# A decoder's self attention and last cross attention as one pipeline, with the experts in the same block

## The chip, the cores and the metric

The kernel runs on one core of a Trainium2 chip. The metric is the device time of one execution in microseconds (us), the median of several runs. Engines are named as in the profile: PE is TensorE, PEld its weight loads, DVE is VectorE, ACT is ScalarE, POOL is GpSimd, and SP is SyncE, which here only issues transfers.

## The reference

Two decoder layers with a residual stream `x` of 128 sequences of 64 tokens, width 128, in float32:

```
x = x + linear_attention(layernorm(x))                    # layer 0
x = x + cross_attention(layernorm(x), ctx)                # layer 0, 16 heads of 8
x = x + bit_ffn(layernorm(x))                             # layer 0
x = x + self_attention(layernorm(x))                      # layer 1, 16 heads of 8, low-rank terms
x = x + masked_cross_attention(layernorm(x), ctx, mask)   # layer 1
x = x + experts(layernorm(x))                             # layer 1
```

In the two attentions at issue each token's query is scored against the 64 keys of its sequence, a softmax follows (with masked keys at -1e9 in the second one), and the weighted values go through an output matrix. The experts take the most probable of eight per token, `y = (silu(h @ a_e) * (h @ g_e)) @ w2_e`, and scale it by that probability.

## The kernel before

`x` stays on chip as 64 tiles of 128 tokens (two sequences each). The layer runs as phases; each is a block in which every engine has its own instruction stream, and the streams are ordered by semaphores alone. After each phase comes `end_phase` (L80): a barrier over all engines, clearing of the semaphores, a second barrier. The trace puts the linear attention before 147 us, the first cross attention between 165 and 541, the bit-quantized feed-forward up to 795, the self attention (names `sa_`) up to 1159, the masked and routed cross attention (`xa_`) up to 1586, and the experts (`exp_`) from 1595 to the end.

`softmax_attention` (L585) serves all three softmax attentions. It is software-pipelined by hand: body `t` of an engine works on several tiles at once, for instance statistics and normalization for tile t+6 (DVE L387, L392; POOL L399 and on), transposes for t+5 (PE), projections and key masks for t+4 (PE L1025 to L1027, ACT L919, L923, POOL L870 into `km`), scores for t+3 (PE L998, with the mask bias by L991), and for t+1 the product of weights and values (PE L1063). The output matrix (PE L1057) and residual add (DVE L763) belong to tile t. POOL adds the output bias to the residual of tile t+4 (L877). So a pipeline starts at t=-6 and is full some six bodies later.

`pipeline_ring` (L122) writes out the first bodies up to t=0, loops over the middle with four bodies per turn, and writes out the rest. In a loop, tile indices and the values that semaphores are waited for are registers; written out they are constants.

In the last cross attention (`route=True`) more is added. Normalization for the router (POOL's second group of small operations, PE L1018, L1053), and every eight tiles a group step: DVE takes the best expert of 1024 tokens, its probability, and by PE matmuls with triangular matrices each token's place in a list sorted by expert (bodies r = 3 to 6 of the group, all ordered by the semaphore `order`; the last are L812 and L813). POOL then sends each tile's 128 rows to those places in DRAM by an indirect DMA (L882, the "scatter" into `x_sorted`): it is the last item in POOL's body and concerns tile t-15. Here PE, DVE and ACT use `pipeline_groups` (L134): bodies -6 to 16 are written out, 17 to 56 loop in five turns of eight, 57 on is written out. POOL's bodies are all written out. When the last group is placed, DVE computes by 13 dependent small steps (`totals`, L825 to L840) which expert owns each of the 71 sorted tiles and at which row it starts.

`experts` (L1251) is a block of its own with its own PSUM. For tile t SP loads a row number (L1286), the 128 rows (L1288), and the owner's first weight matrix of 512 KB (L1293), three to four tiles ahead. DVE normalizes, PE transposes (L1365), multiplies for gate and up (L1373, L1377), ACT takes Silu, DVE multiplies, PE applies the second matrix (L1385), and POOL stores with an indirect DMA (L1349).

Context tiles and masks are loaded by SP in the attention's own stream: the context for tile t+5 waits until the previous one was transposed, the mask for t+4 until the previous one was turned into a bias (`mb`, on DVE).

Of the kernel before, what the change touches and what calls it, by code (L numbers as in the profile page):

```python
# [1 line left out]

# [48 lines left out]
WRING = 4  # L51
NO_TOKEN = 2.0 ** 20
# [93 lines left out]
def col(t, n=1):  # L146
    return bass.ds(t, n)
# [437 lines left out]
def softmax_attention(nc, k, tag, w, bo, bias_q, bias_k, ctx_in, mask_in, route=False):  # L585
    with ExitStack() as ctx:
# [6 lines left out]
        cross = ctx_in is not None  # L593
        masked = mask_in is not None
# [6 lines left out]
        qb = sb("qb", [P, 2])  # L601
# [40 lines left out]
        nt = k.nt  # L642
# [6 lines left out]
        def live(n):  # L649
            return not isinstance(n, int) or 0 <= n < nt  # L650

        def run(eng, body):
            if route:
                pipeline_groups(eng, nt, 6, 2 * GROUP, GROUP - 1, body)
            else:
                pipeline_ring(eng, nt, 6, lambda t, r: body(t, r, None))

        def grouped(t):
            return route and (not isinstance(t, int) or GROUP + 2 <= t)

        with nc.Block() as block:
            @block.sync
# [15 lines left out]
            def _(dve):  # L678
                if bias_q is None:
                    nc.vector.memset(qb[:, :], 0.0)  # L680
                else:
                    nc.vector.tensor_tensor(qb[:, :], qmask, bias_q.broadcast_to([P, 2]), ALU.mult)
# [29 lines left out]
                def body(t, r, g):  # L712
# [20 lines left out]
                    if live(t + 6):  # L733
                        wait(dve, s["shift"], t + 6)
                        layernorm_stats(nc, dve, k, t + 6, ln)
                        dve.wait_ge(ln["stats"], t + 7)
                    if route and live(t - 1):
                        dve.wait_ge(s["rstats"], t)
                        wait(dve, s["rxn"], t - 2)
# [12 lines left out]
                    if route and live(t - 1):  # L752
# [6 lines left out]
                    if live(t):  # L759
                        dve.wait_ge(s["biased"], t + 1)  # L760
                        dve.wait_ge(s["y_done"], t + 1)
                        xs = k.x[:, col(t), :].rearrange("p a d -> p (a d)")
                        nc.vector.tensor_tensor(xs, xs, ps_y[:, 0:D], ALU.add).then_inc(s["x_done"], 1)  # L763
                    if route and live(t):
                        dve.wait_ge(s["x_done"], t + 1)
                    if masked and live(t + 4):
                        dve.wait_ge(s["mask_in"], 32 * (t + 5))
                        wait(dve, s["s_done"], 2 * t + 8)
                        nc.vector.tensor_scalar(mb[:, :, :], mi[:, :, :], 0.0, MASKED, ALU.is_equal, ALU.mult).then_inc(s["mb"], 1)
                    if route and live(t):  # L770
# [725 lines left out]
```

## Time and profile before

| | |
|---|---|
| Median of three runs | 1814.5 us (1814.04 to 1817.04) |
| Profiled execution | own time 1816.98 us, span 1815.1 us |
| Mean granted TensorE clock | 0.957 |
| Busy shares of the span | PE 91%, PEld 75%, DVE 73%, ACT 72%, POOL 51% |
| Instructions | 50254 |
| Moved by DMA | 107.73 MB, of it 0.49 MB and 0.35 MB instructions (q8, q14) |

The profile is of one execution. Its page gives the busy share of each engine in 40 slices, and in two of the slices of the second layer PE falls to 6 tenths or less: the one around the end of the self attention (1134 to 1180 us, 6) and the one with the end of the routed cross attention (1543 to 1588 us, 4). Instructions that wait show in square brackets how long their engine was idle before and what released it. The busy share of a whole span says little here, since each phase has a limit of its own.

### The profile page before, as it was taken

Reading aid. Unit: us, or ns where it says so; the run is one execution under the profiler, and the core shown is the slowest. Engines: PE = TensorE matmul, PEld = TensorE weight load, DVE = VectorE, ACT = ScalarE, POOL = GpSimd, SP = SyncE. Lnnn points to the kernel's source line nnn. Section 1 sums busy time; section 2 is a strip of 40 time slices with the busy share of each in tenths; the row PEclk is TensorE's granted clock in tenths of the full one; section 3 lists DMA queues with packets and bytes.
Section 4 is the critical chain, followed back from the end, with each engine's and each line's share of the span. In section 5 each row is a group of like instructions: output and inputs, shape, how many; then the busy total and the mean of one; then the engine's idle time right before and its main releaser. Section 6 shows DMA issues by size and latency. Waiting matters only on the chain. (4 is left out here: it accounts for less than half of the span.)

```text
span 1815.1 us, 50254 instructions
## 1 busy us (share of the span) xinstructions
PE 1646.7 (91%) x12187; PEld 1357.3 (75%) x12188; DVE 1326.2 (73%) x4238; ACT 1308.9 (72%) x3582; POOL 917.4 (51%) x2450
## 2 busy tenths in 40 slices
PE   6996899999988999969999999699999999479997
PEld 4775788888864444438888888588888888379997
DVE  5887587878767888857878788489888888534443
ACT  6994788888867777758888888488888888322332
POOL 4551555555524333325555454256788888624443
PEclk9998799999998999979999999799999999789999
DMA  8980000000000000000000000000111111057775
GB/s 213 402 349 2 14 12 13 12 13 12 13 6 1 0 0 0 0 1 1 0 0 0 0 0 0 11 25 24 32 34 34 32 34 33 30 171 230 234 231 156
DMA packets 85175, 107.73 MB, mean 59 GB/s; under 512 B 33682, under 2 KB 62501, under 8 KB 85102
## 3 DMA queue, kind: packets, MB, share of 16 engines
q1 hardware_dynamic: 80494, 98.01, 17.2%
q0 software_dynamic: 4320, 8.53, 1.3%
q8 instruction: 30, 0.49, 0.1%
q14 instruction: 43, 0.35, 0.1%
q10 hardware_dynamic: 288, 0.34, 0.1%
HBM read 63.18 MB, written 44.12 MB: 59 GB/s over the span
## 5 line engine op out<-in xcount | busy, mean ns | idle before, releaser
L1063 PE MATMUL xa_ps_o<-xa_vb,xa_pt 128*128 128x96 f32 x2048 | 246.3, 273 | 0.0
L1063 PEld LDWEIGHTS xa_ps_o<-xa_vb,xa_pt 128*128 128x128 f32 x2048 | 239.0, 192 | 0.0
L906 ACT ACTIVATE xa_pt<-xa_ps_pt 128x512 f32<-128x512 f32 x256 | 139.2, 594 | 84.1 <-PE xa_ps_pt L980 83.9
L718 DVE TENSOR_REDUCE xa_mx<-xa_ps_s 128x8 f32<-128x512 f32 x256 | 164.9, 686 | 20.9 <-PE xa_ps_s L998 17.0
L1240 PE MATMUL ffn_ps_h<-w1t,ffn_xdt 128*128 128x512 f32 x384 | 176.8, 596 | 0.0
L870 POOL TENSOR_TENSOR xa_km<-xa_kt,const_sb 128x256 f32<-128x256 f32 x256 | 152.7, 618 | 35.1 <-ACT xa_kt L919 28.1
L724 DVE TENSOR_TENSOR xa_pr<-xa_ps_s,xa_mx 128x512 f32<-128x512 f32 x256 | 163.7, 679 | 0.2
L900 ACT ACTIVATE xa_pr<-xa_pr 128x512 f32<-128x512 f32 x256 | 147.2, 622 | 4.2 <-DVE xa_pr L724 1.4
L998 PE MATMUL xa_ps_s<-xa_km,xa_qm 64*128 64x256 f32 x1024 | 144.3, 401 | 4.0 <-POOL xa_km L870 4.0
L980 PEld LDWEIGHTS xa_ps_pt<-const_sb,xa_pr 128*128 128x128 f32 x1024 | 111.6, 143 | 41.7 <-issue 41.4
L980 PE MATMUL xa_ps_pt<-const_sb,xa_pr 128*128 128x128 f32 x1024 | 141.5, 282 | 0.0
L399 POOL TENSOR_TENSOR xa_ln_ve<-xa_ln_mv,xa_ln_eps 128x1 f32<-128x1 f32 x128 | 24.4, 190 | 231.2 <-DVE xa_ln_mv L392 221.3
L746 DVE TENSOR_TENSOR xa_on<-xa_ps_o,xa_ri 64x64 f32<-64x64 f32 x512 | 113.8, 222 | 16.1 <-DVE xa_ln_st L387 3.4
L1063 PE MATMUL sa_ps_o<-sa_vb,sa_pt 128*128 128x96 f32 x1024 | 123.2, 273 | 0.0
L1240 PEld LDWEIGHTS ffn_ps_h<-w1t,ffn_xdt 128*128 128x128 f32 x384 | 73.5, 192 | 64.4 <-issue 62.5
L1063 PEld LDWEIGHTS sa_ps_o<-sa_vb,sa_pt 128*128 128x128 f32 x1024 | 119.5, 192 | 0.1
L1326 DVE TENSOR_TENSOR exp_hg<-exp_silu,exp_ps_u 128x512 f32<-128x512 f32 x71 | 48.8, 687 | 89.5 <-ACT exp_silu L1308 69.2
L998 PEld LDWEIGHTS xa_ps_s<-xa_km,xa_qm 64*128 64x128 f32 x1024 | 98.2, 193 | 17.9 <-POOL xa_km L870 5.2
L906 ACT ACTIVATE sa_pt<-sa_ps_pt 128x512 f32<-128x512 f32 x128 | 69.6, 595 | 50.4 <-PE sa_ps_pt L980 50.3
L1303 ACT ACTIVATE exp_xt<-exp_ps_t 128x128 f32<-128x128 f32 x71 | 19.7, 278 | 117.2 <-PE exp_ps_t L1365 117.2
L923 ACT ACTIVATE xa_qm<-xa_ps_j,xa_qb,const_sb 128x128 f32<-128x128 f32 x256 | 102.8, 457 | 0.0
L870 POOL TENSOR_TENSOR sa_km<-sa_kt,const_sb 128x256 f32<-128x256 f32 x128 | 76.2, 617 | 28.3 <-ACT sa_kt L919 28.3
(288 smaller groups left out, 4715.5 us busy)
## 6 DMA issues: line engine op xcount, KB each, us to landing
exp_w1b<-in_L_ffn_w_dram SPq DMA_DIRECT2D x71, 512.0 KB, 3.5
x_sorted<-no_row SPq DMA_DIRECT2D x1, 34320.0 KB, 95.3
xa_cn<-in_ctx_dram SPq DMA_DIRECT2D x128, 64.0 KB, 1.7
exp_xg<-x_sorted SPq DMA_DIRECT2D x71, 66.0 KB, 2.5
xa_mi<-in_mask_BxSxS_ik_dram SPq DMA_DIRECT2D x128, 32.0 KB
out_dram<-exp_y,exp_token POOLq DMA_INDIRECT x71
x_sorted<-x_sb,place POOLq DMA_INDIRECT x64, 2.4
x_sb<-in_x_dram SPq DMA_DIRECT2D x1, 512.0 KB, 5.6
```

What stands on the lines that cost most here:

```text
L718: nc.vector.tensor_reduce(mx[:, 8 * hf:8 * hf + 8], scores_of(hf), axis=AX.X, op=ALU.max).then_inc(s["max_done"], 1)
L724: nc.vector.tensor_tensor(pr[(r + 3) % 2][:, 512 * hf:512 * hf + 512].rearrange("p (c x) -> p c x", x=S), scores_of(hf), mx[:, 8 * hf:8 * ...
L746: last = nc.vector.tensor_tensor(on[S * b:S * b + S, :, h2, :], o[rows, :, b, HD * h2:HD * h2 + HD], ri[rows, :, b].unsqueeze(2).broadcast ...
L870: last = nc.gpsimd.tensor_tensor(km[:, b, :, :], kt[:, b, :].unsqueeze(1).broadcast_to([P, NPH, S]), kmask.unsqueeze(2).broadcast_to([P, N ...
L900: nc.scalar.activation(c, c, ACT.Exp).then_inc(s["exp_done"], 1)
L906: nc.scalar.activation(pt[:, 512 * hf:512 * hf + 512], ps_pt[hf][:, :], ACT.Copy).then_inc(s["pt_sb"], 1)
L923: nc.scalar.activation(qm[:, :, h2, :], q_in, ACT.Identity, bias=qb[:, h2:h2 + 1], scale=qmask[:, h2:h2 + 1]).then_inc(s["q_sb"], 1)
L980: last = nc.tensor.transpose(ps_pt[hf][:, P * i:P * i + P], pr[(r + 1) % 2][:, c:c + P], ident)
L998: last = nc.tensor.matmul(ps_s[:, hf, :].rearrange("p (g b c) -> p g b c", g=4, b=2)[:, :, b, :], qm[rows, b, :, :].rearrange("p h c -> p ...
L1063: last = nc.tensor.matmul(ps_o[:, 2 * VW * g:2 * VW * g + av_w], pt[:, P * g:P * g + P], vb[(r + 1) % RING][:, 2 * VW * g:2 * VW * g + av_ ...
L1240: last = nc.tensor.matmul(ps_h[(r + 1) % 2][:, :], xdt[(r + 3) % RING][:, j, :, :].rearrange("p b q -> p (b q)"), k.w1t[:, j, :, :].rearra ...
L1326: nc.vector.tensor_tensor(hg[q][:, :], sa[q][:, :], ps_u[q][:, :], ALU.mult).then_inc(s["hg"], 1)
```

## The change

`softmax_attention` takes a list of segments with weights, biases and inputs of their own; the first cross attention is one segment, the self attention and the routed cross attention are two segments of one pipeline, `sx1`, of 128 tiles in one block. Body t of this pipeline handles tiles of either segment, so that tile 64 (the first routed one) enters while tile 58 is in the middle. Loops, now of eight bodies per turn, remain only in segments without routing (bodies 1 to 56 of each); from body 57 on every engine's stream is written out, to t=134, on POOL to 142. The routing's constants are set up with the pipeline's other constants, at its start. In POOL's body the scatter of tile t-15 now comes first. SP's context and mask loads count the routed tiles from 0 and wait for the pipeline's counters; the first context tile is loaded at the start. DVE waits for its own residual adds at t=58 and 65.

The experts' streams follow in the same block, with no block end, barrier or clearing between, and use the attention's PSUM banks. SP waits for the 13 steps of the totals, loads the first three weight matrices, then waits for all scatters and goes on as before; PE waits for the totals; ACT begins with a Silu of one column.

```diff
+TOTALS = 13
...
-def softmax_attention(nc, k, tag, w, bo, bias_q, bias_k, ctx_in, mask_in, route=False):
+@dataclass
+class Segment:
+    w: object
+    bo: object
+    bias_q: object
+    bias_k: object
+    ctx_in: object = None
+    mask_in: object = None
+    route: bool = False
+def softmax_attention(nc, k, tag, segs, after=None):
...
+        off = nt * (len(segs) - 1)
+        total = nt * len(segs)
...
-        def run(eng, body):
-            if route:
-                pipeline_groups(eng, nt, 6, 2 * GROUP, GROUP - 1, body)
-            else:
-                pipeline_ring(eng, nt, 6, lambda t, r: body(t, r, None))
-        def grouped(t):
-            return route and (not isinstance(t, int) or GROUP + 2 <= t)
+            return not isinstance(n, int) or 0 <= n < total
+        def at(t, seg):
+            return segs[t // nt if seg is None else seg]
+        def tile_of(t, seg):
+            return t - nt * (min(max(t // nt, 0), len(segs) - 1) if seg is None else seg)
+        def routed(t, seg):
+            return route and (0 <= t - off < nt if seg is None else seg == len(segs) - 1)
+        def grouped(t, seg):
+            return route and (t - off >= GROUP + 2 if seg is None else seg == len(segs) - 1)
+        def run(eng, body, trail=GROUP - 1):
+            lead = 6
+            for t in range(-lead, 1):
+                body(t, t % GROUP, 0, None)
+            turns = (nt - lead - 1) // GROUP
+            done = 0
+            for seg in range(len(segs)):
+                first = nt * seg
+                if seg:
+                    start = first + 2 * GROUP + 1
+                    for t in range(done + 1, start):
+                        body(t, t % GROUP, (t - off) // GROUP, None)
+                    done = start - 1
+                turns = (first + nt - lead - 1 - done) // GROUP
+                if route and seg == len(segs) - 1:
+                    turns = 0
+                if turns:
+                    base = done + 1
+                    with eng.Fori(0, turns) as turn:
+                        for u in range(GROUP):
+                            body(turn * GROUP + (base + u), (base + u) % GROUP, turn + (base + u - off) // GROUP, seg)
+                    done += GROUP * turns
+            for t in range(done + 1, total + (trail if route else 0)):
+                body(t, t % GROUP, (t - off) // GROUP, None)
...
-                    if live(t + 5):
-                        wait(sp, s["t_done"], t + 5)
+                    if not isinstance(t, int) or 0 <= t + 5 < nt:
+                        if not isinstance(t, int) or t + 5 > 0:
+                            wait(sp, s["t_done"], t + off + 5)
                         sp.dma_start(cn[:, :], ctx_in[col(t + 5), :, :].rearrange("a p d -> p (a d)")).then_inc(s["ctx_in"], 16)
-                    if masked and live(t + 4):
+                    if masked and (not isinstance(t, int) or 0 <= t + 4 < nt):
                         wait(sp, s["mb"], t + 4)
...
+                        if off and isinstance(t, int) and t in (off - 6, off + 1):
+                            dve.wait_ge(s["x_done"], t)
...
-                def body(t, r, g):
+                def body(t, r, g, seg):
+                    n = t - off
+                    if routed(t - 15, seg):
+                        m = n - 15
+                        pool.wait_ge(s["order"], 16 * (m // GROUP) + 16)
+                        pool.wait_ge(s["rtail"], m + 1)
+                        nc.gpsimd.indirect_dma_start(
+                            out=k.x_sorted[:, :], out_offset=bass.IndirectOffsetOnAxis(ap=k.place[:, m:m + 1], axis=0),
+                            in_=k.xr[:, m, :], in_offset=None).then_inc(s["scattered"], 16)
                     if live(t + 6):
...
-                    if route and live(t - 15):
-                        n = t - 15
-                        pool.wait_ge(s["order"], 16 * (n // GROUP) + 16)
-                        pool.wait_ge(s["rtail"], n + 1)
-                        nc.gpsimd.indirect_dma_start(
-                            out=k.x_sorted[:, :], out_offset=bass.IndirectOffsetOnAxis(ap=k.place[:, n:n + 1], axis=0),
-                            in_=k.xr[:, n, :], in_offset=None).then_inc(s["scattered"], 16)
+                        xs = k.x[:, col(tile_of(t + 4, seg)), :].rearrange("p a d -> p (a d)")
+                        nc.gpsimd.tensor_tensor(xs, xs, at(t + 4, seg).bo, ALU.add).then_inc(s["biased"], 1)
+                run(pool, body, 2 * GROUP - 1)
                 if route:
-                    for t in range(-6, nt + 2 * GROUP - 1):
-                        body(t, t % GROUP, t // GROUP)
                     pool.wait_ge(s["scattered"], 16 * nt)
-                else:
-                    run(pool, body)
...
+            if after is not None:
+                after(nc, k, ctx, block, s["scattered"], s["totals"],
+                      [ps_s[:, 0, :], ps_s[:, 1, :], ps_pt[0][:, :], ps_pt[1][:, :], ps_o[:, :], ps_y[:, :], ps_j[:, :]])
...
+    ps_g, ps_u, ps_y, ps_t = banks[0:2], banks[2:4], banks[4:6], banks[6]
...
+    @block.sync
+    def _(sp):
+        sp.wait_ge(totals, TOTALS)
+        def weights(t, r, free=0):
+            e = sp.value_load(k.owner[0:1, col(t)], min_val=0, max_val=E - 1)
+            wait(sp, s["up_done"], free)
+            sp.dma_start(w1b[r % WRING][:, :], w1[bass.ds(e, 1), :, :].rearrange("one d f -> d (one f)")
+                         ).then_inc(s[f"w_in{r % WRING}"], 16)
+        for t in range(3):
+            weights(t, t)
+        sp.wait_ge(scattered, 16 * nt)
+        def body(t, r):
+            if live(t + 4):
+                first = sp.value_load(k.first_row[0:1, col(t + 4)], min_val=0, max_val=N_ROWS - P)
+                wait(sp, s["t_done"], t + 3)
+                sp.dma_start(xg[(r + 4) % XRING][:, :], k.x_sorted[bass.ds(first, P), :]).then_inc(s[f"x_in{r % 2}"], 16)
+            if live(t + 3) and (not isinstance(t, int) or t >= 0):
+                weights(t + 3, r + 3, t)
...
+    @block.scalar
+    def _(act):
+        nc.scalar.activation(warm[:, :], k.const[:, C_ONES:C_ONES + 1], ACT.Silu)
...
+    @block.tensor
+    def _(pe):
+        pe.wait_ge(totals, TOTALS)
...
-            softmax_attention(nc, k, "sa1", k.wa[1], k.bo[:, 1, :], k.bias[:, 2:3], k.bias[:, 3:4], None, None)
-            k.end_phase()
-        if 5 in phases:
-            softmax_attention(nc, k, "xa1", k.wa[2], k.bo[:, 2, :], None, None, c2, m2, True)
-            k.end_phase()
-        if 6 in phases:
-            experts(nc, k, out, a["L1_ffn_w1"])
+            softmax_attention(nc, k, "sx1", [Segment(k.wa[1], k.bo[:, 1, :], k.bias[:, 2:3], k.bias[:, 3:4]),
+                                             Segment(k.wa[2], k.bo[:, 2, :], None, None, c2, m2, True)],
+                              lambda *at: experts(*at, out, a["L1_ffn_w1"]))
```

## Rows read from the trace of the kernel before

**Rows 1.** Windows: span; busy and count by engine; clock, DMA; looped and written-out routed tiles

```profile
1405.44:1453.84 48.40, 45.19 (x395) 41.03 (x394) 42.15 (x137) 40.79 (x108) 39.55 (x105) 1.00 0.12 33
1231.96:1278.41 46.45, 45.28 (x396) 40.50 (x394) 42.95 (x137) 40.78 (x108) 30.35 (x96) 1.00 0.10 25
```

**Rows 2.** Timeline: start, duration, instruction, [idle before <-releaser]; self to routed attention

```profile
1145.37 1.92 PE L1063 MATMUL sa_ps_o<-sa_vb,sa_pt 128*128 128x96 f32 x16
1153.89 1.92 PE L1063 MATMUL sa_ps_o<-sa_vb,sa_pt 128*128 128x96 f32 x16
...
1158.42 0.29 DVE L763 TENSOR_TENSOR x_sb<-x_sb,sa_ps_y 128x128 f32<-128x128 f32 x1 [1.35 <-PE sa_ps_y L1057]
1160.12 0.34 SPq L667 DMA_DIRECT2D xa_cn<-in_ctx_dram  x1
...
1162.44 0.45 DVE L696 CAST xa_twice<-const_sb 64x128 bf16<-64x128 f32 x2
...
1163.66 0.29 DVE L387 BATCH_NORM_STATS2 xa_ln_st<-x_sb 128x6 f32<-128x128 f32 x1
...
1187.19 0.98 PE L1063 MATMUL xa_ps_o<-xa_vb,xa_pt 128*128 128x96 f32 x7
...
1192.62 0.25 PE L1063 MATMUL xa_ps_o<-xa_vb,xa_pt 128*128 128x96 f32 x1
```

**Rows 3.** Timeline from the routing's totals to the experts' first matmul

```profile
1577.57 0.18 DVE L840 CAST first_row<-xa_route_own 1x71 int32<-1x71 f32 x1
...
1583.97 0.95 POOL L882 DMA_INDIRECT x_sorted<-x_sb,place  x1 [0.30 <-issue]
1585.23 0.96 POOL L882 DMA_INDIRECT x_sorted<-x_sb,place  x1 [0.30 <-issue]
1595.54 0.34 SPq L1288 DMA_DIRECT2D exp_xg<-x_sorted  x1
...
1596.67 0.34 SPq L1288 DMA_DIRECT2D exp_xg<-x_sorted  x1
...
1601.11 2.05 PE L1373 MATMUL exp_ps_g<-exp_xt,exp_w1b 128*128 128x128 f32 x8 [1.74 <-DMA exp_w1b<-in_L_ffn_w_dram]
```

**Rows 4.** Page, DMA issues: count, KB each, median us to landing

```profile
exp_w1b<-in_L_ffn_w_dram SPq DMA_DIRECT2D x71, 512.0 KB, 3.5
x_sorted<-x_sb,place POOLq DMA_INDIRECT x64, 2.4
```

**Rows 5.** Timeline: handovers POOL to PE, written out (1175) and looped (1436)

```profile
1175.55 1.19 POOL L870 TENSOR_TENSOR xa_km<-xa_kt,const_sb 128x256 f32<-128x256 f32 x2 [2.51 <-ACT xa_kt L917]
...
1176.79 0.61 PE L991 MATMUL xa_ps_s<-xa_mb,xa_twice 64*128 64x512 bf16 x2 [1.21 <-POOL xa_km L870]
...
1436.99 1.19 POOL L870 TENSOR_TENSOR xa_km<-xa_kt,const_sb 128x256 f32<-128x256 f32 x2
...
1438.51 0.39 PE L991 MATMUL xa_ps_s<-xa_mb,xa_twice 64*128 64x512 bf16 x2 [0.76 <-POOL xa_km L870]
...
1438.75 1.08 POOL L882 DMA_INDIRECT x_sorted<-x_sb,place  x1 [0.17 <-issue]
...
1439.45 0.18 DVE L392 BATCH_NORM_AGGREGATE xa_ln_mv<-xa_ln_st 128x2 f32<-128x6 f32 x1
...
1439.87 0.20 POOL L399 TENSOR_TENSOR xa_ln_ve<-xa_ln_mv,xa_ln_eps 128x1 f32<-128x1 f32 x1
```

**Rows 6.** DMA queues from 1300 to 1500 (loop): packets, MB, share of 16 engines

```profile
q8 instruction: 3, 0.05, 0.1%
q14 instruction: 7, 0.06, 0.1%
```

**Rows 7.** DMA queues from 1187 to 1284 (written out)

```profile
q8 instruction: 7, 0.11, 0.5%
q14 instruction: 8, 0.07, 0.3%
```

**Rows 8.** Timeline: the last store of the kernel

```profile
1806.68 0.99 POOL L1349 DMA_INDIRECT out_dram<-exp_y,exp_token  x1 [0.16 <-issue]
```

More of the change, by code:

```diff
@@ L1 @@
 from contextlib import ExitStack
+from dataclasses import dataclass
 import numpy as np
@@ L1000, in body @@
                                     qm[rows, b, :, :].rearrange("p h c -> p (h c)"), km[rows, b, :, :],
-                                    start=not masked, stop=not masked or b == 1)
+                                    start=not mask, stop=not mask or b == 1)
                                 if b == 1:
@@ new lines, in experts, with live @@
+    ps_g, ps_u, ps_y, ps_t = banks[0:2], banks[2:4], banks[4:6], banks[6]
+    warm = sb("warm", [P, 1])
+    names = ["x_in0", "x_in1", "xn", "t_done", "t_sb", "gate_done", "up_done", "silu", "hg", "y_done", "y_sb",
+             "carried", "stored0", "stored1"] + [f"w_in{i}" for i in range(WRING)]
+    s = {n: k.sem("exp_" + n) for n in names}
+    out_v = out.rearrange("b s d -> (b s) d")
+    def live(n):
+        return not isinstance(n, int) or 0 <= n < ne
+    @block.sync
[16 more added lines that the diff above has]
+                weights(t + 3, r + 3, t)
+        pipeline_ring(sp, ne, 4, body, XRING)
@@ new lines, in _, with body @@
+    @block.vector
+    def _(dve):
+        def body(t, r):
+            if live(t + 3):
+                row = xg[(r + 3) % XRING]
+                q = (r + 1) % 2
+                dve.wait_ge(s[f"x_in{q}"], 8 * (t + 3 - q) + 16)
+                wait(dve, s["t_done"], t + 3)
+                nc.vector.tensor_scalar(xn[:, :], row[:, 0:D], row[:, MEAN:MEAN + 1], row[:, RSTD:RSTD + 1],
+                                        ALU.subtract, ALU.mult).then_inc(s["xn"], 1)
+            if live(t + 1):
+                q = (r + 1) % 2
+                dve.wait_ge(s["silu"], t + 2)
+                dve.wait_ge(s["up_done"], t + 2)
+                wait(dve, s["y_done"], t)
+                nc.vector.tensor_tensor(hg[q][:, :], sa[q][:, :], ps_u[q][:, :], ALU.mult).then_inc(s["hg"], 1)
+            if live(t):
+                row = xg[r % XRING]
+                q = r % 2
+                wait(dve, s[f"stored{q}"], 8 * (t - q))
+                dve.wait_ge(s["y_done"], t + 1)
+                nc.vector.scalar_tensor_tensor(y[q][:, :], ps_y[q][:, 0:D], row[:, GATE:GATE + 1], row[:, 0:D],
+                                               ALU.mult, ALU.add)
+                nc.vector.tensor_scalar(token[q][:, :], row[:, TOKEN:TOKEN + 1], 1.0, None,
+                                        ALU.mult).then_inc(s["y_sb"], 1)
+        pipeline_ring(dve, ne, 4, body, XRING)
@@ new lines, in _, with body @@
+    @block.gpsimd
+    def _(pool):
+        last_token = pool.to_reg(nt * P - 1)
+        def body(t, q):
+            if live(t):
+                wait(pool, s["carried"], t)
+                pool.wait_ge(s["y_sb"], t + 1)
+                nc.gpsimd.tensor_tensor(carrier[:, :], k.const[:, C_ONES:C_ONES + 1],
+                                        k.const[:, C_ONES:C_ONES + 1], ALU.add).then_inc(s["carried"], 1)
+                nc.gpsimd.indirect_dma_start(
+                    out=out_v[:, :], out_offset=bass.IndirectOffsetOnAxis(ap=token[q][:, :], axis=0),
+                    in_=y[q][:, :], in_offset=None, bounds_check=last_token, oob_is_err=False
+                ).then_inc(s[f"stored{q}"], 16)
+        pipeline_pairs(pool, ne, 3, body)
+        for q in range(2):
+            pool.wait_ge(s[f"stored{q}"], 16 * ((ne + 1 - q) // 2))
```

311 lines of the change are left out of this document (122 added, 189 removed).

## The prediction

> **What bounds the kernel now.** I read the page's granted-clock line, then the chain of waits, then stretches of each stage, and last the timeline at the two ends of the routed cross attention. The chain shows which stages have a single bound: the experts are TensorE's from first matmul to last, and the change leaves their loop as it is. In the routed cross attention the windows view gives a looped stretch of eight tiles 48.40 us, in which PE is busy 45.19, and a written-out stretch of eight 46.45 us with PE busy 45.28 [rows 1]. So a routed tile costs 6.05 us in the loop, 5.81 written out, and 5.65 if PE never waited; the tile is bound by PE and by a chain through POOL and VectorE that ends a little later. The two other places that the change touches are holes. From the last attention-times-value matmul of the self attention to the first of the routed part 33.30 us pass, where the next two lie 5.43 apart [rows 2]. And PE waits for the experts' first rows long after the last scatter was issued [rows 3].
>
> **The change part by part.**
>
> *One pipeline instead of two.* Before, the self attention drains, the block ends, and the routed part fills again. In one pipeline tile 64 is projected, scored and exponentiated while tiles 59 to 63 finish. The gap of 1187.19 - 1153.89 = 33.30 becomes an ordinary one; I take the first gap behind the hole, 5.43 [rows 2]: -27.9. What is given back: the last tiles of the drain ran with little beside them, 1153.89 - 1145.37 = 8.52 for two [rows 2]; full ones take 2 x 5.43 = 10.9, so +2.3. Merge: -25.6. It can't be much more, since PE's work of a tile stays (-27.9 if the drain's short tiles stayed short as well), and nothing is left of it if the seam drains anyway. Three waits are new at the seam. SP holds the second context tile until tile 64 has been transposed, with the mask of tile 64 queued behind that wait; VectorE needs this mask a body later, about 5.4 us, and the slowest transfer that I have a row for lands in 3.5 [rows 4], so nothing waits: 0, or 3.5 once. VectorE's two waits for its own residual adds of an earlier body: 0.
>
> *Set-up moved.* The routing constants, which filled 1162.44 to 1163.66 inside the hole [rows 2], now stand at the head of the self attention, before VectorE's first statistics. There nothing covers them: +1.2. The second memset of biases is one more small instruction, 0.1.
>
> *Loops of eight instead of four* in the self attention and the first cross attention. Half of the turns are gone. I count 0; all that waits can cost is bounded by what PE idles per tile in a loop, (48.40 - 45.19)/8 = 0.40 [rows 1], at seven turns each, so 6 us either way in the worst case, 1 in likelihood.
>
> *Forty routed tiles written out* (the loop's five turns). The loop shows where its 0.24 us per tile sits: POOL's last key-mask product ends at 1438.18 and PE's mask matmul starts at 1438.51, 0.33 later, in the loop; written out it starts 0.05 after (1175.55 + 1.19 = 1176.74, then 1176.79) [rows 5]. Waits are the same, only the semaphore's target is a register in the loop and a constant outside it. PE and POOL hand over so in each tile, and VectorE's statistics hand back. The written-out stretch of rows 1 has the group work of eight tiles in it but no scatters; the loop has both. POOL's turn with a scatter, by rows: the scatter starts 0.17 after the residual bias, takes 1.08, and the next variance add starts 0.04 later, although VectorE's aggregate had ended at 1439.45 + 0.18 = 1439.63 and the scatter ran to 1439.83 [rows 5]. So the scatter itself already holds the chain up by 0.2 in some turns, and it will do so more when VectorE is earlier. From both sides: 0 if POOL holds the tile at 6.05, and 40 x 0.40 = 16 if every wait of PE goes [rows 1]. I take 5.84, nearest to the written-out row and a little above it for the scatter: 40 x 0.21 = -8.4.
>
> The price of straight-line code is fetching it. The transfers show 3 instruction packets on q8 and 7 on q14 in 200 us of loop (POOL is written out there already), and 7 and 8 in 97 us of written-out tiles [rows 6, 7]: 16.6 tiles, so 0.42 + 0.48 a tile less 0.09 + 0.21, some 0.6 a tile more, 24 packets over the forty. That the written-out stretch is the faster one says that they are covered: 0. The Trainium skill ("Runtime: NRT & Kernel Launch", Instruction fetch mechanics) says that blocks of 16 KiB are fetched ahead in sequence and mostly hidden, and that a taken branch whose target lies outside the two blocks at hand makes the engine wait for a fetch. By that rule the loop's loss would stand at its back edges, five of them, and at the 2.4 us of a transfer the gain would be 12 instead of 8.4; but the loop's 3 packets on q8 in four turns say that a turn isn't fetched again [rows 6], so I keep the sum by the handovers.
>
> *Scatter first in POOL's turn.* In the cycle it keeps its place, between the bias add of one body and the variance add of the next. What changes is the index: one scatter fewer is left when the routing is over. The tail is a row of scatters 1585.23 - 1583.97 = 1.26 apart [rows 3]: -1.3 before the experts. New is a wait: the first scatter of each group now stands ahead of the normalization chain and would hold POOL, and so VectorE's shift and PE's keys, if the group's places were late. They are written in the bodies before, by VectorE's fourth group step, and before the change POOL asked for them at the same moment of the cycle: 0, at worst the scatter's own 1.08 in each of the eight groups, 9 us.
>
> *Experts in the same block.* Before: last scatter issued at 1585.23, landing 2.4 later [rows 3, 4], so at 1587.6; then silence until SP has loaded the first row number and issues the first rows at 1595.54. A barrier elsewhere is cheap: from the end of the self attention's last residual add, 1158.42 + 0.29, to SP's first issue at 1160.12 are 1.4 [rows 2]. So some 5.5 us beyond barriers lie in a block end behind POOL's transfers; at the kernel's end the last store starts at 1806.68 and the span ends at 1815.1, 8.4 later, which speaks for the same thing [rows 8]. In the changed kernel that block end isn't there. Scatter one place earlier, 1583.97, + 2.4 = 1586.4; SP's register load, about 1.0 (estimate from the 1.13 between its later issues); first rows issued at 1587.4. From there the way to the first gate matmul is 1601.11 - 1595.54 = 5.57, of which 1.74 was a wait for weights that the changed kernel loads as soon as the totals are known (1577.57, 10 us before) [rows 3]. So first gate at 1587.4 + 3.83 = 1591.2: -9.9 with the scatter's 1.3 in it. If the silence stays (the scatters' completion, not the block end), only barriers, weights and scatter go: 1.4 + 1.7 + 1.3 = 4.4. The three early weight loads share the engines with the last six scatters: each lands in 3.5 alone, 10.5 one behind the other [rows 4], so until 1588 at most, and a scatter queued behind them could land 2 late. The table load for Silu, now before the first rows, was covered by the weights' wait: 0.
>
> *Sum.* -25.6 + 1.3 - 8.4 - 9.9 = -42.6. The profiled execution took 1816.98 for a span of 1815.1; its own time becomes 1774.4. It lies 2.5 above the median of the runs, 1814.5, so the forecast is 1814.5 - 42.6 = 1771.9.
>
> **The rivals.**
>
> *A, the forecast.* All three gains, 1771.9, within 1766 to 1777.
>
> *B, POOL keeps the routed tile at 6.05.* For it: the scatter that already delays the variance add, and 8 tiles written out without scatters are no proof for 8 with them. Against it: the handover's 0.33 against 0.05 on the cyclic path. Without the 8.4: 1780.3.
>
> *C, the silence before the experts isn't the block end.* Then 4.4 in place of 9.9: 1777.4. For it: I see no instruction in those 7 us that says what they are. Against it: landings of 2.4 everywhere. B and C together: 1785.8.
>
> *D, the other side: straight-line code starves.* From tile 57 on every engine runs 78 bodies and more without a loop, and a fetch that comes late would stop PE. Without the gain of unrolling the kernel stands at 1780.3; 24 packets more, each exposed for a landing of 2.4, cost 58: 1838. It decides from (1814.5 + 3.6 - 1780.3)/24 = 1.6 us exposed per packet. Against it: 15 packets in the written-out stretch, and its tiles are shorter than the loop's [rows 1, 7].
>
> *E, the change doesn't do what it says at the seam.* A wait that is met late (context, mask, or semaphore counts of tile 64) leaves half of the hole: +13, 1784.9. No row speaks for it, but none shows these waits either.
>
> **How the numbers follow.** A 0.62, B 0.16, C 0.10, B and C 0.04, E 0.04, D 0.04. The predicted time is A's. The range leaves out D, E, and B with C, 0.12 together: upward it ends at 1782, with B inside; downward A with tiles at 5.65 instead of 5.84 gives 1764.3. A change within 0.2% (3.6 us) is about what a measurement of this kernel can't tell from none. All cases but D are more than that faster; D is slower, and of its chance a quarter would end near zero. So faster 0.96, the same 0.01, slower 0.03.
>
> **What would show each step.** Seam: PE's attention-times-value matmuls about 5.4 apart through tiles 60 to 70, and the clock not falling as it did. Unrolling: 5.8 to 5.9 per routed tile over tiles 85 to 120 of the pipeline, and 0.05 between POOL's product and PE's mask matmul. Experts: three weight issues before the last scatters, the first rows issued within 4 us of the last scatter's start, gate matmul without a wait for weights. Wrong would be: routed tiles at 6.05 with POOL's scatter ending at the variance add (B), 10 us from last scatter to first rows (C), PE stops of 2 us with "issue" as releaser in front and instruction packets at the same time (D), or a hole at 59 to 65 (E).

## The result and the profile after

The changed kernel takes 1774.47 us (1773.16 to 1777.18, four runs) against 1815.47 (1814.04 to 1817.04, four runs, the three shown and one more): 41.0 us less, ratio 0.9776 with a 95% interval of 0.9759 to 0.9793. Forecast were 42.6 less and 1771.9; the range 1764 to 1782 holds it. Its profiled execution took 1777.18 with a span of 1775.1, 40.0 below that of before.

The seam first, in the timeline of the changed kernel (start, duration, instruction): PE's attention-times-value matmuls of tiles 62, 63 and 64.

```profile
1153.61 1.92 PE L1125 MATMUL sx_ps_o<-sx_vb,sx_pt 128*128 128x96 f32 x16
1158.98 1.92 PE L1125 MATMUL sx_ps_o<-sx_vb,sx_pt 128*128 128x96 f32 x16
1164.34 1.92 PE L1125 MATMUL sx_ps_o<-sx_vb,sx_pt 128*128 128x96 f32 x16
```

Tile 64, the first routed one, follows tile 63 by 5.36; before it was 33.30 [rows 2]. The windows view of this place (the columns of rows 1) has PE busy for all of it, at a granted clock of 1.00:

```profile
1150.00:1175.00 25.00, 25.00 (x211) 21.75 (x211) 21.25 (x64) 20.91 (x56) 12.26 (x34) 1.00 0.10 26
```

In the kernel before, PE was busy for 18.98 of the hole's 33.30, at a granted clock of 0.59:

```profile
1153.89:1187.19 33.30, 18.98 (x94) 14.14 (x92) 15.64 (x56) 11.66 (x32) 11.52 (x33) 0.59 0.07 19
```

The start of the pipeline on VectorE, with the constants between the old set-up and the first statistics:

```profile
799.74 0.16 DVE L737 TENSOR_TENSOR sx_qb<-const_sb,bias_cols 128x2 f32<-128x2 f32 x1 [1.44 <-PEq L86]
...
801.70 0.45 DVE L751 CAST sx_twice<-const_sb 64x128 bf16<-64x128 f32 x2
...
802.92 0.29 DVE L794 BATCH_NORM_STATS2 sx_ln_st<-x_sb 128x6 f32<-128x128 f32 x1
```

From the first set-up to the first statistics 3.18 pass, in the trace before 1.95. The routed tiles and the handover, to be read against rows 1 and 5:

```profile
1302.18:1349.25 47.07, 45.37 (x395) 40.44 (x394) 43.19 (x137) 40.77 (x108) 39.50 (x105) 1.00 0.13 36
```

```profile
1379.14 1.19 POOL L938 TENSOR_TENSOR sx_km<-sx_kt,const_sb 128x256 f32<-128x256 f32 x2
...
1380.39 0.39 PE L1051 MATMUL sx_ps_s<-sx_mb,sx_twice 64*128 64x512 bf16 x2 [0.51 <-POOL sx_km L938]
...
1380.91 1.08 POOL L914 DMA_INDIRECT x_sorted<-x_sb,place  x1 [0.17 <-issue]
...
1382.85 0.18 POOL L401 TENSOR_TENSOR sx_ln_ve<-sx_ln_mv,sx_ln_eps 128x1 f32<-128x1 f32 x1 [0.86 <-DVE sx_ln_mv L394]
```

Eight tiles take 47.07, PE is busy for 45.37 of it; from the end of POOL's product (1379.14 + 1.19) to PE's mask matmul 0.06 pass. And the way to the experts, against rows 3:

```profile
1547.03 0.18 DVE L900 CAST first_row<-sx_route_own 1x71 int32<-1x71 f32 x1
...
1548.21 2.80 SPq L1349 DMA_DIRECT2D exp_w1b<-in_L_ffn_w_dram  x3
...
1553.43 0.95 POOL L914 DMA_INDIRECT x_sorted<-x_sb,place  x1 [0.30 <-issue]
1556.92 7.68 SPq L1359 DMA_DIRECT2D exp_xg<-x_sorted  x5
...
1560.61 1.92 PE L1444 MATMUL sx_ps_s<-exp_xt,exp_w1b 128*128 128x128 f32 x8
```

Last scatter to first rows: 3.49 instead of 10.31. The first gate matmul waits for no weights. A ledger by the same anchors in both traces:

| Stretch (us) | Before | After | Difference |
|---|---|---|---|
| start to feed-forward's first instruction | 541.79 | 541.31 | -0.5 |
| feed-forward, to self attention's first instruction | 255.11 | 258.43 | +3.3 |
| from there to first attention-times-value | 25.16 | 26.91 | +1.7 |
| tiles 0 to 61 | 323.31 | 321.60 | -1.7 |
| tiles 61 to 63 | 8.52 | 10.73 | +2.2 |
| tile 63 to 64 | 33.30 | 5.36 | -27.9 |
| tiles 64 to 80 | 91.22 | 90.77 | -0.5 |
| tiles 80 to 120 | 242.27 | 235.31 | -7.0 |
| tile 120 to last scatter | 64.55 | 63.01 | -1.5 |
| last scatter to first rows | 10.31 | 3.49 | -6.8 |
| first rows to first gate matmul | 5.57 | 3.69 | -1.9 |
| from there to the end | 213.99 | 214.49 | +0.5 |

The sum is -40.1 in rounded terms, -40.0 by the spans. The row from the self attention's first instruction on lost 1.7, of which the set-up explains 1.2.

### The profile page after: what moved, and what is told of

Its sections match the earlier page's. It is cut to its first block, busy times and chain, and to the rows that moved or that the text cites. A ratio compares the mean times of both kernels' runs of the same rounds, so it can differ in the third digit from the quotient of the medians.

```text
span 1775.1 us, 48972 instructions
## 1 busy us (share of the span) xinstructions
PE 1639.9 (92%) x12187; PEld 1350.6 (76%) x12188; DVE 1328.1 (75%) x4227; ACT 1311.3 (74%) x3583; POOL 916.8 (52%) x2450
## 4 chain that ended last, share of the span: by engine, by line
PE 36%; DVE 8%; POOL 4%; issue 4%; ACT 1%; DMA 1%; DVEq 0%; SPq 0%; ACTq 0%; POOLq 0%
PE sx_ps_o L1125 9%; PE sx_ps_s L1058 5%; PE sx_ps_pt L1039 5%; PE sx_ps_s L1444 4%; PE sx_ps_pt L1448 4%; PE sx_ps_y L1119 2%; DVE sx_on L806 2%; PE sx_ps_y L1456 2%; PE sx_ps_o L1456 2%; DVE sx_pr L780 1%; POOL sx_km L938 1%; PE sx_ps_j L1087 1%; PE sx_ps_j L1088 1%; PE sx_ps_j L1089 1%; DVE sx_mb L829 1%
## 5 line engine op out<-in xcount | busy, mean ns | idle before, releaser
L1125 PE MATMUL sx_ps_o<-sx_vb,sx_pt 128*128 128x96 f32 x2048 | 246.2, 273 | 0.0
L1125 PEld LDWEIGHTS sx_ps_o<-sx_vb,sx_pt 128*128 128x128 f32 x2048 | 239.0, 192 | 0.0
L965 ACT ACTIVATE sx_pt<-sx_ps_pt 128x512 f32<-128x512 f32 x256 | 139.1, 594 | 74.4 <-PE sx_ps_pt L1039 74.2
L774 DVE TENSOR_REDUCE sx_mx<-sx_ps_s 128x8 f32<-128x512 f32 x256 | 164.8, 685 | 12.3 <-PE sx_ps_s L1058 8.4
L938 POOL TENSOR_TENSOR sx_km<-sx_kt,const_sb 128x256 f32<-128x256 f32 x256 | 152.7, 618 | 25.5 <-ACT sx_kt L979 22.9
L780 DVE TENSOR_TENSOR sx_pr<-sx_ps_s,sx_mx 128x512 f32<-128x512 f32 x256 | 163.5, 679 | 0.1
L959 ACT ACTIVATE sx_pr<-sx_pr 128x512 f32<-128x512 f32 x256 | 147.1, 622 | 3.9 <-DVE sx_pr L780 1.0
L1058 PE MATMUL sx_ps_s<-sx_km,sx_qm 64*128 64x256 f32 x1024 | 141.2, 395 | 4.9 <-POOL sx_km L938 4.9
L1039 PE MATMUL sx_ps_pt<-const_sb,sx_pr 128*128 128x128 f32 x1024 | 140.8, 281 | 0.0
L1125 PE MATMUL xa_ps_o<-xa_vb,xa_pt 128*128 128x96 f32 x1024 | 123.3, 274 | 0.0
```

What stands on the lines that cost most here:

```text
L774: nc.vector.tensor_reduce(mx[:, 8 * hf:8 * hf + 8], scores_of(hf), axis=AX.X, op=ALU.max).then_inc(s["max_done"], 1)
L780: nc.vector.tensor_tensor(pr[(r + 3) % 2][:, 512 * hf:512 * hf + 512].rearrange("p (c x) -> p c x", x=S), scores_of(hf), mx[:, 8 * hf:8 * ...
L938: last = nc.gpsimd.tensor_tensor(km[:, b, :, :], kt[:, b, :].unsqueeze(1).broadcast_to([P, NPH, S]), kmask.unsqueeze(2).broadcast_to([P, N ...
L959: nc.scalar.activation(c, c, ACT.Exp).then_inc(s["exp_done"], 1)
L965: nc.scalar.activation(pt[:, 512 * hf:512 * hf + 512], ps_pt[hf][:, :], ACT.Copy).then_inc(s["pt_sb"], 1)
L1039: last = nc.tensor.transpose(ps_pt[hf][:, P * i:P * i + P], pr[(r + 1) % 2][:, c:c + P], ident)
```

## The experiments

All are edits of the changed kernel. Each was timed beside the kernel before on its chip, where that took 1816.0 to 1818.0, so ratios to it are compared: the changed kernel has 0.9776.

**The routed tiles looped again.**

```diff
-                if route and seg == len(segs) - 1:
+                if route and seg == len(segs) - 1 and not loop:   # loop=False on POOL alone
                     turns = 0
```

> The changed kernel with bodies 81 to 120 of the pipeline (the 40 routed tiles) as five turns of a loop again on PE, DVE and ACT; POOL stays written out, the scatter stays first. Theory (writing out gains, by the handover of POOL to PE): a routed tile goes from 5.88 back to about 6.05, 40 x 0.17 = 7 us longer than the changed kernel, some 1781 to 1782. Rival (the gain came from the scatter's new place): tiles stay at 5.88, 1774 to 1775.

1783.83, ratio 0.9820 (0.9807 to 0.9834). Two attention-times-value matmuls eight tiles apart, and a handover:

```profile
1302.09 0.69 PE L1125 MATMUL sx_ps_o<-sx_vb,sx_pt 128*128 128x96 f32 x5
...
1351.31 0.58 PE L1125 MATMUL sx_ps_o<-sx_vb,sx_pt 128*128 128x96 f32 x4
...
1382.72 1.19 POOL L938 TENSOR_TENSOR sx_km<-sx_kt,const_sb 128x256 f32<-128x256 f32 x2
...
1384.24 0.39 PE L1051 MATMUL sx_ps_s<-sx_mb,sx_twice 64*128 64x512 bf16 x2 [0.79 <-POOL sx_km L938]
```

49.22 for eight tiles, where the same eight of the changed kernel take 47.07; over the forty tiles 6.14 each against 5.88. The handover is back at 0.33. The trace shows what stands in it: behind POOL's product PE's sequencer (the part of an engine that carries out waits, branches and register arithmetic) runs two register instructions and a semaphore instruction from 1383.94 on, and the weight load starts at 1384.21; in the changed kernel the load itself carries that wait and starts at 1380.38, 0.05 after the product. So writing out gains, and more than I expected: this loop is slower than the one of the kernel before (6.06). The loss is uneven: by tile of the group it is 0.23, 0.08, 0.64, 0.07, 0.52, 0.14, 0.29 and 0.05, though the handover is at 0.3 or more in all but the first of the forty bodies. How much of the 0.26 per tile is the handover's, and how much belongs to the turn of the loop, this run doesn't separate.

**The scatter last again.**

```diff
-                    if routed(t - 15, seg):
...
                         nc.gpsimd.tensor_tensor(xs, xs, at(t + 4, seg).bo, ALU.add).then_inc(s["biased"], 1)
+                    if routed(t - 15, seg):
...
```

> The changed kernel with POOL's scatter as the last item of its body again, routed part still written out. Theory: routed tiles stay at 5.88, only one scatter more stands in the tail, +1.3 us, 1775 to 1776. Rival (the scatter's place made the tiles shorter): tiles at 6.05 and +8, 1782 to 1783.

1777.12, ratio 0.9778 (0.9764 to 0.9791).

```profile
1301.08 0.58 PE L1125 MATMUL sx_ps_o<-sx_vb,sx_pt 128*128 128x96 f32 x4
...
1348.11 0.58 PE L1125 MATMUL sx_ps_o<-sx_vb,sx_pt 128*128 128x96 f32 x4
```

47.03: written out, the scatter's place makes no difference to the tile. From the last attention-times-value matmul to the last scatter it is 26.72 instead of 25.47, the one scatter more.

**Loops of four.**

```diff
-                        for u in range(GROUP):
+                        for u in range(RING):      # 14 turns in place of 7
```

> The changed kernel with loops of four bodies instead of eight in the first cross attention and in the self attention. Theory (half of the turns cost their back edges): self attention tiles from 5.27 back to 5.31, +1.7 us there and +0.8 in the first cross attention, 1777. Rival (loops of eight gain nothing, the difference is chance): 1774 to 1775 and 5.27 per tile.

1776.52, ratio 0.9775 (0.9762 to 0.9789), no difference in time, and yet the trace shows 5.303 per tile in both attentions, against 5.275, which cost 1.6 and 1.9. The cost goes with the turn: in loops of four, three tiles of each four take 5.32 and the other 5.24, in loops of eight three of each eight, so some 0.24 per turn. What pays for them is the feed-forward, whose code isn't touched: 255.4 instead of 258.4. More of that below.

**The seam undone.**

```diff
-            softmax_attention(nc, k, "sx1", [Segment(...), Segment(..., c2, m2, True)], ...)
+            softmax_attention(nc, k, "sa1", [Segment(...)])
+            k.end_phase()
+            softmax_attention(nc, k, "xa1", [Segment(..., c2, m2, True)], ...)
```

> The changed kernel with the seam undone: self attention and routed cross attention as two pipelines in two blocks with a phase end between, everything else as changed (routed part written out, experts in the second's block). Theory: the 33.3 us hole is back for 5.4, two short drained tiles give 2.2 back, the constants move off the self attention's start: +24 to +25, 1798 to 1800. Rival (part of the gain came from the clock, or sits elsewhere): less than 20.

1802.49, ratio 0.9920 (0.9905 to 0.9936); the span is 26.2 above the changed kernel's.

```profile
1154.39 1.92 PE L1125 MATMUL sa_ps_o<-sa_vb,sa_pt 128*128 128x96 f32 x16
...
1187.33 1.88 PE L1125 MATMUL xa_ps_o<-xa_vb,xa_pt 128*128 128x96 f32 x15
```

The hole is 32.94. With the drained tiles (8.51 for two, 10.73 in the changed kernel) the seam costs 27.6 - 2.2 = 25.4, and the constants leave the self attention's start. The 1 to 2 us above the expected range lie in the experts' stage, 217.4 from the first gate matmul to the end instead of 214.5. No run edits the loop of that stage, and yet in the fourteen profiles it takes 205.6 to 211.0 from the first gate matmul to the last store; so I put such differences down to no edit.

**The experts in a block of their own.**

```diff
-            if after is not None:
-                after(nc, k, ctx, block, ...)
+        if after is not None:
+            k.end_phase()
+            with nc.Block() as block:
+                after(nc, k, ctx, block, ...)      # rows first, weights behind them, as before
```

> The changed kernel with the experts in a block of their own again: after the pipeline's block the phase end with its two barriers, then the experts with the old order of SP's loads (first rows first, weights behind). Theory: the silence after the last scatter is back (last scatter to first rows 10.3 instead of 3.5, +6.8) and the wait for the first weights (+1.9): +8.7 on the changed kernel. Rival (the silence was something of the old kernel's tail, such as the scatters' completion): +2 to +3.

1788.66, ratio 0.9839 (0.9824 to 0.9854).

```profile
1551.38 0.96 POOL L914 DMA_INDIRECT x_sorted<-x_sb,place  x1 [0.30 <-issue]
...
1561.40 0.35 SPq L1356 DMA_DIRECT2D exp_xg<-x_sorted  x1
```

10.02 from last scatter to first rows and 5.81 from there to the gate matmul, as before: +8.65 together, as expected. The span is 11.8 longer: besides these 8.65, the experts' stage took 219.7 from the first gate matmul to the end instead of 214.5, and the stages ahead of the last scatter 2.1 less.

**The same without the block's drain of GpSimd's DMA rings.**

```diff
-        with nc.Block() as block:
+        with nc.Block(no_gpsimd_drain=route) as block:
```

> As the run with the experts in their own block, but the block of the pipeline ends without the drain of GpSimd's DMA rings (an option of the block; POOL has waited for all scatters by their semaphore anyway). Theory (the silence is this drain): last scatter to first rows falls from 10.3 to about 5, +3.3 on the changed kernel. Rival (barriers and clearing take the time whatever POOL has sent): the same as without the option, +8.7.

1786.88, ratio 0.9832 (0.9817 to 0.9847).

```profile
1550.12 0.96 POOL L914 DMA_INDIRECT x_sorted<-x_sb,place  x1 [0.30 <-issue]
...
1560.15 0.35 SPq L1356 DMA_DIRECT2D exp_xg<-x_sorted  x1
```

10.03: nothing gained. As I had put it, the theory fell; what was left open is whether the phase end's own barriers drain as well. The trace answers that, since it records the drains too, as instructions of POOL's sequencer. By source line (count, shortest, median and longest duration in ns, first and last start) the block's end in the kernel before, then the first barrier of the phase end in this run:

```profile
L661 POOLq DRAIN  x1: 5289/5289/5289, 1587.7 to 1587.7; - x1
```

```profile
L84 POOLq DRAIN  x6: 34/41/5285, 7.5 to 1552.9; - x6
```

Leaving the drain out of the block's end moved the same 5.29 us to the first barrier.

**And without it in the barriers of the phase end.**

```diff
-        self.nc.all_engine_barrier()
+        self.nc.all_engine_barrier(sem_only=True)     # both of them, for this phase end
```

> As the run with the experts in their own block and the block's drain left out, with the two barriers of the phase end on semaphores alone as well (the plain barrier may hold a drain of its own). Theory (the silence is a drain of GpSimd's DMA rings, wherever it stands): last scatter to first rows 4.5 to 5.5 instead of 10.0. Rival (clearing and barriers themselves take it): 10 again.

1779.59, ratio 0.9796 (0.9780 to 0.9812).

```profile
1550.99 0.96 POOL L914 DMA_INDIRECT x_sorted<-x_sb,place  x1 [0.30 <-issue]
...
1555.70 1.45 SPq L1356 DMA_DIRECT2D exp_xg<-x_sorted  x2
```

4.71. With clearing and two barriers still there the silence is gone, and no drain of POOL over 0.13 is left in the trace at this place: it was a drain on POOL, and the first place that drains pays it.

**The last block ended without the drain.**

```diff
-        with nc.Block() as block:
+        with nc.Block(no_gpsimd_drain=route) as block:   # experts in it, as changed
```

> The changed kernel with its last block ended without the drain of GpSimd's DMA rings; POOL still waits by semaphore for all stores. Theory (the same drain stands at the kernel's end, 8.4 us from the last store's start to the span's end): 3 to 5 us shorter than the changed kernel, 1770 to 1772. Rival (the end of the span is the landing of the stores and the runtime's own end): no difference.

1770.14, ratio 0.9734 (0.9721 to 0.9747). The end of the changed kernel and of this one, span and last store:

```profile
span 1775.1 us, 48972 instructions
...
1766.66 0.99 POOL L1418 DMA_INDIRECT out_dram<-exp_y,exp_token  x1 [0.16 <-issue]
```

```profile
span 1769.6 us, 48975 instructions
...
1767.05 0.99 POOL L1418 DMA_INDIRECT out_dram<-exp_y,exp_token  x1 [0.16 <-issue]
```

From the last store to the end 8.44 and 2.55: 5.9 us, more than I expected. The drain that the trace of the changed kernel has there took 5.86; here there is none.

**The group step spread.**

```diff
-                        if r == 5:
+                        if r == 6:
                             dve.wait_ge(s["ex_out"], g)
...
-                        if r == 6:
+                        if r == 7:
                             dve.wait_ge(s["rk_sb"], g)
...
-                    if routed(t - 15, seg):
+                    if routed(t - 16, seg):
```

VectorE's operations of a group stood in bodies 3 to 6 as 4, 4, 2 and 6; now they stand in bodies 3 to 7 as 3, 2, 3, 3 and 5.

> The changed kernel with the routing's group step spread over five bodies instead of four (two to four VectorE operations less in the fullest body; PE's and ACT's part one body later; scatters one tile later). Theory (a routed tile lies 0.23 above PE's 5.65 because the group step's VectorE operations stand in front of the chain to PE in its bodies): tiles of 5.75 to 5.8 instead of 5.88, -4 to -8, less about 2 in the tail: 1769 to 1772. Rival (PE's extra matmuls and POOL's turn set it): tiles stay, +2.

1779.21, ratio 0.9787 (0.9774 to 0.9801). Eight tiles take 46.98 (47.07 in the changed kernel). By the bodies of a group the distances were 6.17, 5.59, 5.64, 5.59, 5.66, 6.61, 5.89, 5.92 and became 6.18, 6.16, 5.59, 5.63, 5.59, 6.05, 6.21, 5.56: some 2.2 us per group above the 5.6 of the other bodies, either way. The excess moved with the step, so the step makes it; but it didn't shrink when it was spread, so it isn't the fullest body that costs. What would take it away stays open.

**Three edits together.**

```diff
+        with nc.Block(no_gpsimd_drain=route) as block:
...
+                    if route and isinstance(t, int) and t == -6:
+                        route_setup()              # behind VectorE's first statistics
...
-                    if routed(t - 15, seg):
+                    for m in scatters(n):          # two per body from n = 63 to 66
```

> The changed kernel, its last block ended without the drain, the seven routing constants set up in the first body behind VectorE's first statistics (where it waits for POOL), and the scatters of the group before the last sent two per body from body 63 of the routed part on, so that none is left when the last group's places are there. Theory: -5.9 for the drain (shown), -0.7 to -1 for the constants, -2.0 in the tail (the last eight scatters start at the last place instead of two later): 8.5 to 9 us shorter than the changed kernel, and 2.5 to 3 shorter than the changed kernel without the drain. Rival (POOL's turns with two scatters hold the drain of the pipeline up): the tail gives nothing, 6.5 to 7.

1771.52, ratio 0.9755 (0.9741 to 0.9768): no better than the drain alone. The constants gave 0.6 (26.33 from first set-up to first attention-times-value, 26.91 in the changed kernel). The tail lost:

```profile
1551.82 0.95 POOL L926 DMA_INDIRECT x_sorted<-x_sb,place  x1 [0.31 <-issue]
...
1556.66 1.42 SPq L1371 DMA_DIRECT2D exp_xg<-x_sorted  x2
```

From the last attention-times-value matmul to the last scatter 26.35 instead of 25.47, so the rival was right: POOL's doubled scatters stand in front of the last tiles' routing, and the last group's places are ready 16.3 after that matmul instead of 14.2. And 4.84 instead of 3.49 to the first rows: the three weight loads now begin (1547.86) 4.0 before the last scatter instead of 5.2, which may be why.

**All attention loops written out.**

```diff
-                turns = (first + nt - lead - 1 - done) // GROUP
+                turns = 0
```

> As the run with three edits, and all loops of the first cross attention and the self attention written out (112 bodies more). Theory (a register's target in a wait costs, a constant doesn't): 5.25 per tile instead of 5.275, 112 x 0.025 = 2.8 us shorter than with loops. Rival (so much straight-line code is fetched too late): PE stops in front of which no other engine is named, longer than with loops.

1765.94, ratio 0.9721 (0.9707 to 0.9735), 5.6 below the run before it on the same chip. Per tile 5.245 and 5.247 in the two attentions, instead of 5.275, some -1.7 each. The two profiles are 4.0 apart, and 1.0 of that is the feed-forward; the other 1.6 of the 5.6 lie between these two executions and the medians. The time per tile is what the theory said, but not for its reason: in these attentions the register waits cost PE nothing that shows, since five tiles of each turn of eight took 5.24 in the loop as well. Gone are the 0.24 us of each turn.

**The feed-forward written out too,** with one scatter per body again.

```diff
-                pipeline_ring(pe, nt, 7, body)      # the same on DVE, ACT, POOL of bit_ffn
+                for t in range(-7, nt): body(t, t % RING)
```

> As the run with all attention loops written out (block end without drain and constants in the first body included), but with one scatter per body in the tail as in the changed kernel, and the feed-forward's loops written out as well. Theory: the feed-forward's unchanged loop has one tile in four that is longer (in the changed kernel also by 0.12 more than before: 2.15 against 2.03 between two of its reciprocals, 16 turns, 1.9 us), and that belongs to the turn of the loop; written out it falls from some 257 us to 250; the tail gives 2.2 back. 1757 to 1760. Rival (the long tile is the data's or the buffers' period of four, not the loop's turn): the feed-forward stays at 255 to 258, only the tail's 2.2 go: 1763 to 1764.

1754.09, ratio 0.9653 (0.9639 to 0.9666), 20 below the changed kernel: the version that beats both. The feed-forward takes 242.7 in place of 258.4, where I had expected 250: the other steps of its turn became shorter too (last section). Last scatter and first rows are back at 25.48 and 3.72.

## Why the prediction was right

*Seam.* Forecast -25.6, measured -27.9 + 2.2 = -25.7. The hole closed to 5.36, the new waits held nothing, the granted clock stayed at 1.00, and the run with the seam undone brings it back (25.4).

*Set-up.* Forecast +1.3, measured 3.18 - 1.95 = +1.2. Up to the first attention-times-value matmul 0.5 more were lost; no run here explains them.

*Forty tiles written out.* Forecast -8.4 at 5.84 per tile, measured -7.0 at 5.88. The handover fell from 0.33 to 0.06, as named, and comes back with the loop; that all of the gain is the handover's is argued and not shown, since a turn of the loop costs something of its own. What was off is the 5.81 that I started from. The group step makes four tiles of a group longer, and the stretch of rows 1 ends before the fourth: in the changed kernel tile 16, just behind that stretch, takes 6.17, where tile 8 took 5.69. With these 0.5 the stretch comes to 5.87 per tile. The scatter, for which I had added 0.03, held nothing: tiles 18 to 20, which have one each, take 16.88, and tiles 10 to 12, which have none, 16.90. Rival B is out. One wait that I put at 0 is there, though it costs no tile: POOL stands still for 0.98 before the first scatter of a group (0.17 before the others), whose places were ready only 0.29 earlier; with the scatter last that wait is gone, and the same tiles take as long. The two looped kernels differ, 6.14 with the scatter first and 6.06 with it last, but in more than the scatter's place.

*Scatter.* Forecast -1.3, measured -1.3 from last matmul to last scatter.

*Experts.* Forecast -8.6 from the last scatter on, measured -6.8 - 1.9 = -8.7. Rival C is out: the silence was a drain of POOL's, not the scatters' completion. I had written that no instruction says what these microseconds are; the drain of 5.29 stands in the trace, among the sequencer's instructions. I had read it from the kernel's last store as well [rows 8], and that same drain was there to be taken.

*Fetch (D).* The page after has

```profile
q8 instruction: 46, 0.75, 0.2%
q14 instruction: 56, 0.45, 0.1%
```

or 102 instruction packets against 73 before, 29 more where I had counted 24; no stop of PE came of them, not even of the 189 of the last run, where the longest wait of PE with no releaser but "issue" is 0.2. The Trainium skill ("Runtime: NRT & Kernel Launch", Instruction fetch mechanics) has this prefetch as mostly hidden; the trace agrees.

*Where it was off.* Loops of eight I had counted at nothing; they gave 1.6 + 1.9, by the run with loops of four. And the feed-forward, which the prediction didn't touch, lost 3.3. These two nearly cancel. Of what is left between 42.6 and the 40.0 of the spans, 1.4 is on the routed tiles, 0.5 at the self attention's start, and 0.9 up to the first cross attention's first attention-times-value matmul, a time that differs by 2.1 among the fourteen profiles. That two terms that I hadn't sized have opposite signs is luck: the steps of the sum hold one by one, but the total is as close as it is in part by chance.

## What to carry to other kernels

Read a phase border from the last productive instruction of one side to the first of the other, and compare it with borders that differ in one thing: the border behind POOL's DMAs cost some 5.5 us more, and that was the drain, 5.29 in the trace. At the end of the self attention's block, where POOL had sent no DMA, the same drain took 1.71 and had ended 16.9 us before the last residual add did, so it cost nothing. Look for it wherever POOL sends DMAs and a block end or plain barrier follows, the kernel's end included; here POOL had waited for its DMAs by semaphore, and the drain could go. And where engines hand over to each other in every tile, time the handover in a loop and written out: writing forty tiles out, with a handover of 0.06 in place of 0.33, was worth 7 to 10 us here.

## What was not expected of the hardware

The feed-forward's loop runs at two speeds with the same code. Between two of VectorE's reciprocals of a turn (four tiles, eight reciprocals), changed kernel, then the kernel before:

```profile
658.00 0.16 DVE L1223 RECIPROCAL ffn_sc<-ffn_step 128x1 f32<-128x1 f32 x1
660.60 0.16 DVE L1203 RECIPROCAL ffn_sc<-ffn_step 128x1 f32<-128x1 f32 x1
...
665.84 0.16 DVE L1223 RECIPROCAL ffn_sc<-ffn_step 128x1 f32<-128x1 f32 x1
667.99 0.16 DVE L1203 RECIPROCAL ffn_sc<-ffn_step 128x1 f32<-128x1 f32 x1
```

```profile
656.41 0.17 DVE L1157 RECIPROCAL ffn_sc<-ffn_step 128x1 f32<-128x1 f32 x1
658.99 0.16 DVE L1137 RECIPROCAL ffn_sc<-ffn_step 128x1 f32<-128x1 f32 x1
...
664.23 0.16 DVE L1157 RECIPROCAL ffn_sc<-ffn_step 128x1 f32<-128x1 f32 x1
666.26 0.17 DVE L1137 RECIPROCAL ffn_sc<-ffn_step 128x1 f32<-128x1 f32 x1
```

One step per turn is 2.15 (665.84 to 667.99) after and 2.03 (664.23 to 666.26) before, 0.12 x 16 = 1.9 of the 3.3 us; the longest step (658.00 to 660.60, 656.41 to 658.99) is in both. Another 1.2 lies in the first eight tiles, and there it may be the clock: over the first 15 us of the feed-forward the granted clock was 0.50 after and 0.57 before. In all, the feed-forward took 255.1 and 255.4 in the kernel before and with loops of four, 256.8 to 258.4 in the other eleven that looped it. Those two alone have loops of four in the attention ahead of it. No run moved the feed-forward's loop alone, so why its speed differs stays open. Written out, both long steps are gone:

```profile
655.83 0.16 DVE L1232 RECIPROCAL ffn_sc<-ffn_step 128x1 f32<-128x1 f32 x1
657.80 0.17 DVE L1212 RECIPROCAL ffn_sc<-ffn_step 128x1 f32<-128x1 f32 x1
...
668.43 0.16 DVE L1212 RECIPROCAL ffn_sc<-ffn_step 128x1 f32<-128x1 f32 x1
670.00 0.16 DVE L1232 RECIPROCAL ffn_sc<-ffn_step 128x1 f32<-128x1 f32 x1
```

1.97 for each, and for the two steps between them, which took some 2.07 in the loop: 14.2 for four tiles, where the changed kernel takes 15.2. With the buffers still in turns of four, the long steps belong to the turn of the loop, as expected.
